# Eight experts' second product with its weights held and its 320 slots streamed, and the result turned back to rows one expert later

## The chip, the cores and the metric

One core of one Trainium2 chip. The metric is the time of one execution on the device in microseconds; 480.4 us is the median of three timed runs of the kernel before (480.07 to 480.57).

## What is computed

The program is a small network of two layers over 2048 tokens of 256 features: an mLSTM attention, a mixture of experts, a cross attention and three blocks of a quantized linear network. The change is in the mixture of experts. Each token goes to two of 8 experts, each expert takes at most 320 tokens (its slots), and

```python
C = int(CAP_FACTOR * S / E)              # 1.25 * 2048 / 8 = 320
h = jax.nn.relu(jnp.einsum('ecd,edh->ech', xin, w1) + b1[:, None, :])
out = jnp.einsum('ech,ehd->ecd', h, w2) + b2[:, None, :]
out = out * jnp.where(valid, tok_w, 0.0)[:, :, None]
final = jnp.zeros((S + 1, d), xf.dtype).at[idx.reshape(-1)].add(out.reshape(-1, d))[:S]
```

with d = 256, 1024 hidden features, everything in float32.

## The kernel before

It is written engine by engine; each engine runs its own list in order, and semaphores tie them. The words used below: PE multiplies, ACT, DVE and POOL work on tiles, SP issues loads and stores. The experts are computed one after the other, with every float32 operand split into a high and a low part (`_hi`, `_lo`), so that a product is three matmuls: hi x hi, hi x lo, lo x hi.

For expert e the parts are these. SP loads W1 and W2 into `w1_raw` and `w2_raw` (one buffer each) and the slots' rows into `xin` (two buffers). PE turns the slots with six transposes into banks 4 and 5 (`turn_slots`), ACT and DVE split them into `xT_hi` and `xT_lo`. PE's first product (`hidden`) has eight blocks f of 128 hidden features, six matmuls each, with W1 stationary and 320 slots moving, into banks 0 to 3. ACT applies bias and relu into a ring of four tiles `h_ring` (`hidden` on ACT, L743), DVE casts `h_hi` for six of the blocks (L1264), ACT for f = 3 and f = 7 (L747), and DVE subtracts `h_lo` (L1258); the relu of f waits for `h_lo` of f - 4. PE's second product (`results`) has three tiles of at most 128 slots, 24 matmuls each, with h stationary and 256 columns of W2 moving, into banks 6 and 7 in turn. So its result has slots on the partitions: DVE adds b2 (`result`, L1273, with `b2_row` holding b2 on all partitions) into `y_sb`, and SP stores the rows (`store_rows`) into `experts_dram`, out of which POOL later gathers.

W2 is split in two halves: ACT casts `w2_hi` (`w2_first`, L735; the first half once the last expert's second product has ended, the second after the relu of f = 1), POOL subtracts `w2_lo` (L493). W1 is cast by ACT (`w1_first`, L688) and subtracted by DVE (`w1_second`, L1154).

The order on PE, written out by hand: first product of e, turning the slots of e + 1, second product of e. On ACT: first half of W2, the relus with the second half of W2 after f = 1, the slots of e + 1, W1 of e + 1. On DVE: the hidden features, the slots of e + 1, W1 of e + 1 with the three additions of b2 between and after. On SP: W2 of e + 1, W1 of e + 2, slots of e + 2, store of e. Experts 2 to 5 run in a loop of two experts, the others are written out.

Of the kernel before, what the change touches and what calls it, by code (L numbers as in the profile page):

```python
# [12 lines left out]
P = 128  # L13
# [16 lines left out]
def mega_kernel(nc, x, ctx, igate_kernel, igate_bias, fgate_kernel, fgate_bias, gate_w, gate_b,  # L30
# [23 lines left out]
    with ExitStack() as stack:  # L54
# [12 lines left out]
        def sem(name):  # L67
# [25 lines left out]
        wT_lo = sb("wT_lo", [P, NL, DC, D], F32R)  # L93
        b2_row = sb("b2_row", [P, E, D])

# [16 lines left out]
            E * FC + (2 * NBLK + NL) * DC, E * FC + (2 * NBLK + NL) * DC + DC  # L112
        NROWS = BV + DC
        rows = sb("rows", [NROWS, P])
# [40 lines left out]
        def view(buf, at, *shape):  # L155
# [52 lines left out]
        y_sb = place("y_sb", mixed, [P, 2, MT, D])  # L208
        h_ring = place("h_ring", mixed + 8 * KB, [P, 4, CAP])
        H2 = FC // 2  # L210
        FIRST_BANK = (6, 7, 0, 1)
# [40 lines left out]
        ctx_in = [sem(f"ctx_in{g}") for g in range(NG)]  # L252
        gk_in, rows_in, router_in, attnw_in, ffnw_in, b2_in, biasrow_in = (
            sem(n) for n in ("gk_in", "rows_in", "router_in", "attnw_in", "ffnw_in", "b2_in", "biasrow_in"))
        q_in = sem("q_in")
# [34 lines left out]
        vtok_copied = sem("vtok_copied")  # L290
        xin_turned, xT_hi_ready, xT_lo_ready, h_done, relu_ready, y_done, y_ready = (
            sem(n) for n in ("xin_turned", "xT_hi_ready", "xT_lo_ready", "h_done", "relu_ready", "y_done", "y_ready"))

# [22 lines left out]
        def _(sp):  # L316
            xv = x.rearrange("t p d -> p t d")
            cv = ctx.rearrange("t p d -> p t d")
            for g in range(NG):
                sp.dma_start(xres[:, g * G:(g + 1) * G, :], xv[:, g * G:(g + 1) * G, :]).then_inc(x_in[g], 16)  # L320
                sp.dma_start(ctx_tok[:, g * G:(g + 1) * G, :], cv[:, g * G:(g + 1) * G, :]).then_inc(ctx_in[g], 16)
            for at, src in ((B1, b1), (GA, ln_gamma), (BE, ln_beta), (BI, biases)):
                n = src.shape[0] * src.shape[1] // P
                sp.dma_start(rows[at:at + n, :], src.rearrange("n (c p) -> (n c) p", p=P)).then_inc(rows_in, 16)
# [10 lines left out]
            sp.dma_start(wv_sb[:, :, :], Wv.rearrange("(c p) n -> p c n", p=P)).then_inc(attnw_in, 16)  # L335
            sp.dma_start(b2_row[:, :, :], b2.partition_broadcast(P)).then_inc(b2_in, 16)
            sp.dma_start(bias_row[:, :, :],
# [21 lines left out]
            def store_rows(e, j):  # L359
                rows_e = experts_dram[bass.ds(e * CAP, CAP), :]  # L360
                sp.wait_ge(y_ready, MT * e + MT)
                sp.dma_start(rows_e[0:(MT - 1) * P, :].rearrange("(m p) d -> p m d", p=P),
                             y_sb[:, j, 0:MT - 1, :]).then_inc(y_out[j], 16)
                sp.dma_start(rows_e[(MT - 1) * P:CAP, :], y_sb[0:MTAIL, j, MT - 1, :]).then_inc(y_out[j], 16)
# [16 lines left out]
            def expert(e, j, slots=True, w1_too=True, w2_too=True):  # L381
                if w2_too:
                    next_w2(e + 1)
                if w1_too:
                    next_w1(e + 2)
                if slots:
                    sp.wait_ge(xin_turned, DC * e + DC)
                    load_slots(e + 2, j)
                store_rows(e, j)

            with sp.Fori(0, E // 2 - 1) as k:
                for j in range(2):
                    expert(2 * k + j, j)
            expert(E - 2, 0, slots=False, w1_too=False)
            expert(E - 1, 1, slots=False, w1_too=False, w2_too=False)

# [176 lines left out]
        def _(act):  # L573
# [153 lines left out]
            def w2_first(e, k):  # L727
                act.wait_ge(w2_in, 16 * e + 16)
                if k == 0:
                    if isinstance(e, int) and e == 0:  # L730
                        act.wait_ge(logits_done, NB)
                    else:
                        act.wait_ge(y_done, MT * e)
                half = slice(k * H2, (k + 1) * H2)
                nc.scalar.copy(w2_hi[:, half, :], w2_raw[:, half, :]).then_inc(w2_hi_ready, 1)  # L735

            def hidden(e, j):
                act.wait_ge(b1_ready, e + 1)
                for f in range(FC):
# [8 lines left out]
                    if f == 1:  # L748
                        w2_first(e, 1)

            def expert(e, j, follows=True):
# [6 lines left out]
            slots_hi(0)  # L758
            expert(0, 0)
            expert(1, 1)  # L760
            with act.Fori(1, E // 2 - 1) as k:
                for j in range(2):
                    expert(2 * k + j, j)
            expert(E - 2, 0)
            expert(E - 1, 1, follows=False)

# [106 lines left out]
        def _(dve):  # L873
# [394 lines left out]

            def result(e, j, m):
                n = P if m < MT - 1 else MTAIL  # L1270
                dve.wait_ge(y_done, MT * e + (m + 1))
                bb = b2_row[0:n, bass.ds(e, 1), :].rearrange("p a d -> p (a d)")
                vec.tensor_tensor(y_sb[0:n, j, m, :], bank[6 + (MT * j + m) % 2][0:n, 0:D], bb, ALU.add).then_inc(y_ready, 1)  # L1273

            def expert(e, j, first=False, follows=True):
                hidden(e)
                if follows:
                    slots_lo(e + 1, 1 - j)
                    w1_second(e + 1, 0)
                if not first:  # L1280
                    dve.wait_ge(y_out[j], 16 * e - 16 * j)
                result(e, j, 0)
                if follows:
                    w1_second(e + 1, 1)
                result(e, j, 1)
                result(e, j, 2)

            dve.wait_ge(b2_in, 16)
            slots_lo(0, 0)
            expert(0, 0, first=True)  # L1290
            expert(1, 1, first=True)
            with dve.Fori(1, E // 2 - 1) as k:
                for j in range(2):
                    expert(2 * k + j, j)
            expert(E - 2, 0)

# [217 lines left out]
        def _(pe):  # L1514
# [57 lines left out]
            for k in range(2):  # L1572
                turn(bank[5][:, k * P:(k + 1) * P],
                     gates_tok[:, k * NH:(k + 1) * NH, :].rearrange("p h b -> p (h b)")).then_inc(gates_turned, 1)
            pe.wait_ge(rows_in, 96)
            turn(bank[6][:, 0:NROWS], rows[:, :], NROWS).then_inc(cols_turned, 1)
# [145 lines left out]
            def turn_slots(e, j, first=False):  # L1722
                pe.wait_ge(xin_in[j], 16 * e - 16 * j + 32)
                for c in range(DC):
                    if first:
                        pe.wait_ge(heads_copied, NB)
                    else:
                        pe.wait_ge(xT_lo_ready, DC * e - DC + (c + 1))
                    for m in range(MT):
                        n = P if m < MT - 1 else MTAIL  # L1730
# [3 lines left out]
            def hidden(e, j, first=False):  # L1734
                pe.wait_ge(w1_lo_ready, DC * e + DC)
                pe.wait_ge(xT_lo_ready, DC * e + DC)
                for f in range(FC):
# [6 lines left out]
                    for c in range(DC):  # L1744
                        mm(dst, w1_hi[:, c, fs], xT_hi[:, c, :], start=(c == 0), stop=False)  # L1745
                        mm(dst, w1_hi[:, c, fs], xT_lo[:, c, :], start=False, stop=False)  # L1746
                        ins = mm(dst, w1_lo[:, c, fs], xT_hi[:, c, :], start=False, stop=(c == DC - 1))  # L1747
                    ins.then_inc(h_done, 1)

            def results(e, j, first=False):  # L1750
                for m in range(MT):
                    n = P if m < MT - 1 else MTAIL
                    if first and m < 2:
                        pe.wait_ge(rank_read, NB // 2)
                    else:
                        pe.wait_ge(y_ready, MT * e + m - 1)
                    dst, ms = bank[6 + (MT * j + m) % 2][0:n, 0:D], slice(m * P, m * P + n)
                    for f in range(FC):
                        if m == 0:
                            pe.wait_ge(h_lo_ready, FC * e + (f + 1))  # L1760
                            pe.wait_ge(w2_lo_ready, 2 * e + (f // H2 + 1))
                        mm(dst, h_hi[:, f, ms], w2_hi[:, f, :], start=(f == 0), stop=False)  # L1762
                        mm(dst, h_hi[:, f, ms], w2_lo[:, f, :], start=False, stop=False)  # L1763
                        ins = mm(dst, h_lo[:, f, ms], w2_hi[:, f, :], start=False, stop=(f == FC - 1))  # L1764
                    ins.then_inc(y_done, 1)

            turn_slots(0, 0, True)
            hidden(0, 0, True)
            turn_slots(1, 1)
            results(0, 0, True)  # L1770
            hidden(1, 1)
            turn_slots(2, 0)
            results(1, 1)
            with pe.Fori(1, E // 2 - 1) as k:
                for j in range(2):
                    hidden(2 * k + j, j)
                    turn_slots(2 * k + (j + 1), 1 - j)
                    results(2 * k + j, j)
            for e in range(E - 2, E):
                hidden(e, e % 2)  # L1780
                if e + 1 < E:
                    turn_slots(e + 1, (e + 1) % 2)
                results(e, e % 2)

# [32 lines left out]
            def attn_values(n, c):  # L1817

                g, o = n // DC, n % DC
                if n == 0 and c == 0:  # L1820
                    pe.wait_ge(attnw_in, 32)
                    pe.wait_ge(y_ready, E * MT)
                elif c == 0:
# [9 lines left out]
            for i in range(NB + TO_NORM):  # L1833
# [9 lines left out]
                if 2 <= i < NB + 2:  # L1843
                    b = i - 2
                    pe.wait_ge(xn3T_copied, b + 1)
                    if b == 0:
                        pe.wait_ge(y_ready, E * MT)
                    else:
                        pe.wait_ge(vtok_copied, b)
# [9 lines left out]
                if 1 <= i <= NB:  # L1859
                    b = i - 1  # L1860
                    pe.wait_ge(xn3_ready, b + 1)
                    if b == 0:
                        pe.wait_ge(xT_lo_ready, E * DC)
                    else:
# [113 lines left out]
```

## Time and profile before

| | |
|---|---|
| timed runs | 480.07, 480.57, 480.40 us |
| profiled execution | 480.82 us, span 479.1 us |
| mean granted TensorE clock | 0.924 |
| busy: PE, DVE, ACT, POOL | 89%, 76%, 58%, 47% |
| experts, about | 167 to 306 us of the span |

All times are counted from the start of the span. Matmul durations in the timeline overlap; the starts tell the pace. Granted clock 1.00 is 2.4 GHz and 0.50 is 1.2 GHz. In a row of the timeline the bracket at the end is the time the engine was idle before it, and what released it.

### The profile page before, as it was taken

Reading aid. Unit: us, or ns where it says so; the run is one execution under the profiler, and the core shown is the slowest. Engines: PE = TensorE matmul, PEld = TensorE weight load, DVE = VectorE, ACT = ScalarE, POOL = GpSimd, SP = SyncE. Lnnn points to the kernel's source line nnn. Section 1 sums busy time; section 2 is a strip of 40 time slices with the busy share of each in tenths; the row PEclk is TensorE's granted clock in tenths of the full one; section 3 lists DMA queues with packets and bytes.
Section 4 is the critical chain, followed back from the end, with each engine's and each line's share of the span. In section 5 each row is a group of like instructions: output and inputs, shape, how many; then the busy total and the mean of one; then the engine's idle time right before and its main releaser. Section 6 shows DMA issues by size and latency. Waiting matters only on the chain.

```text
span 479.1 us, 8965 instructions
## 1 busy us (share of the span) xinstructions
PE 428.4 (89%) x2673; PEld 358.0 (75%) x2681; DVE 363.9 (76%) x1155; ACT 275.7 (58%) x685; POOL 224.7 (47%) x211
## 2 busy tenths in 40 slices
PE   1867999999998899999999999849998889989994
PEld 1644777777665589999999999637887678879773
DVE  5727689999955355977797698157999689989985
ACT  1647988888312164564474555006786377597680
POOL 5304244777855331243044124188885466656620
PEclk9996999999755579999999999969999899999999
DMA  9995000111000316264444620022110000000004
GB/s 261 238 392 202 1 1 2 56 51 44 27 21 23 108 59 212 89 216 160 154 166 151 220 90 28 29 87 70 38 27 2 1 0 3 1 0 0 0 32 145
DMA packets 34432, 40.79 MB, mean 85 GB/s; under 512 B 7631, under 2 KB 30183, under 8 KB 34265
## 3 DMA queue, kind: packets, MB, share of 16 engines
q1 hardware_dynamic: 29064, 32.41, 21.2%
q0 software_dynamic: 3728, 7.86, 4.9%
q8 instruction: 19, 0.31, 0.3%
q10 hardware_dynamic: 1600, 0.05, 0.2%
q14 instruction: 21, 0.16, 0.1%
HBM read 31.93 MB, written 11.53 MB: 91 GB/s over the span
## 4 chain that ended last, share of the span: by engine, by line
PE 61%; DVE 16%; issue 8%; ACT 6%; POOL 5%; DMA 2%; DVEq 1%; SPq 0%; ACTq 0%; POOLq 0%
PE bank L1518 8%; PE bank L1762 5%; PE bank L1763 5%; PE bank L1764 5%; PE bank L1745 4%; PE bank L1746 4%; PE bank L1747 4%; PE bank L1604 3%; PE bank L1677 3%; PE bank L1680 3%; PE bank L1619 3%; PE bank L1856 3%; PE bank L1825 2%; POOL small L462 2%; DVE yb L1402 2%
## 5 line engine op out<-in xcount | busy, mean ns | idle before, releaser
L493 POOL TENSOR_TENSOR w_lo<-w_raw,w_hi 128x1024 fp32r<-128x1024 f32 x16 | 38.9, 2449 | 95.8 <-ACT w_hi L735 95.8
L1762 PE MATMUL bank<-w_hi,h_hi 128*128 128x256 f32 (+1 forms) x192 | 55.2, 288 | 0.1
L1763 PE MATMUL bank<-w_lo,h_hi 128*128 128x256 f32 (+1 forms) x192 | 53.9, 281 | 0.0
L1764 PE MATMUL bank<-w_hi,h_lo 128*128 128x256 f32 (+1 forms) x192 | 53.9, 281 | 0.0
L1264 DVE CAST h_hi<-h_ring 128x320 fp32r<-128x320 f32 x48 | 44.6, 941 | 11.2 <-ACT h_ring L743 11.2
L1619 PEld LDWEIGHTS bank<-v_aug,scratch 128*128 128x128 f32 x256 | 33.9, 194 | 16.0 <-issue 11.2
L743 ACT ACTIVATE h_ring<-bank,b_cur 128x320 f32<-128x320 f32 x64 | 32.0, 526 | 22.4 <-DVE h_lo L1258 13.5
L508 POOL DMA_INDIRECT gath<-experts_dram,dest x32 | 33.1, 1035 | 22.4 <-DMA experts_dram<-y_sb 14.4
L519 POOL TENSOR_TENSOR hg_lo<-xnT,hg_hi 128x512 fp32r<-128x512 f32 x24 | 30.9, 1294 | 23.5 <-ACT hg_hi L774 23.5
L1745 PE MATMUL bank<-xT_hi,w_hi 128*128 128x320 f32 x128 | 40.6, 317 | 1.1 <-DVE xT_lo L1246 1.1
L462 POOL TENSOR_TENSOR small<-small,mhalf 128x8 f32<-128x8 f32 x16 | 26.6, 1665 | 31.0 <-DVE small L1049 30.9
L1746 PE MATMUL bank<-xT_lo,w_hi 128*128 128x320 f32 x128 | 40.4, 315 | 0.0
L1747 PE MATMUL bank<-xT_hi,w_lo 128*128 128x320 f32 x128 | 40.4, 315 | 0.0
L474 POOL DMA_INDIRECT slots_dram<-xn,dest x32 | 33.4, 1045 | 12.0 <-issue 7.8
L658 ACT ACTIVATE scratch<-bank,gT 128x128 f32<-128x128 f32 x128 | 36.2, 365 | 3.3 <-PE bank L1592 1.9
L735 ACT CAST w_hi<-w_raw 128x1024 fp32r<-128x1024 f32 x16 | 16.7, 1047 | 35.1 <-PE bank L1764 35.1
L1518 PE MATMUL bank<-ident,scratch 128*128 128x128 f32 x112 | 23.1, 302 | 14.3 <-DVE scratch L1345 7.8
L1604 PE MATMUL bank<-scratch,ctxT 128*128 128x512 f32 x64 | 34.4, 620 | 0.0
L1762 PEld LDWEIGHTS bank<-w_hi,h_hi 128*128 128x128 f32 (+1 forms) x192 | 33.0, 172 | 1.6 <-DVE h_lo L1258 0.9
L1763 PEld LDWEIGHTS bank<-w_lo,h_hi 128*128 128x128 f32 (+1 forms) x192 | 33.1, 172 | 0.0
L1764 PEld LDWEIGHTS bank<-w_hi,h_lo 128*128 128x128 f32 (+1 forms) x192 | 33.0, 172 | 0.0
L1619 PE MATMUL bank<-v_aug,scratch 128*128 128x33 f32 x256 | 31.8, 269 | 0.9 <-DVE scratch L965 0.9
(221 smaller groups left out, 1308.3 us busy)
## 6 DMA issues: line engine op xcount, KB each, us to landing
w_raw<-in_L_ffn_w SPq DMA_DIRECT2D x16, 1024.0 KB, 5.5
slots_dram<-zero_row POOLq DMA_DIRECT2D x1, 2560.0 KB, 15.8
xres<-in_x SPq DMA_DIRECT2D x4, 512.0 KB, 7.5
ctx_tok<-in_ctx SPq DMA_DIRECT2D x4, 512.0 KB, 8.3
xin<-slots_dram SPq DMA_DIRECT2D x8, 256.0 KB, 4.9
experts_dram<-y_sb SPq DMA_DIRECT2D x8, 256.0 KB, 3.1
wraw<-in_L_ffn_qweights SPq DMA_DIRECT2D x6, 256.0 KB, 9.5
out_x<-o_sb SPq DMA_DIRECT2D x3, 512.0 KB, 2.9
```

What stands on the lines that cost most here:

```text
L493: pool.tensor_tensor(w2_lo[:, half, :], w2_raw[:, half, :], w2_hi[:, half, :].bitcast(F32), ALU.subtract).then_inc(w2_lo_ready, 1)
L658: nc.scalar.activation(decay[:, u % 2, h, :], bank[u % 2][:, h * P:(h + 1) * P], ACT.Exp, bias=gT[:, col:col + 1]).then_inc(exp_done, 1)
L1264: vec.tensor_copy(h_hi[:, f, :], h_ring[:, f % 4, :]).then_inc(h_hi_dve, 1)
L1518: return pe.transpose(dst, src, ident[0:n, 0:n])
L1604: mm(bank[2 + u % 2][:, :], ctxT[:, u % 2, b * P:(b + 1) * P], qblk[:, u % 4, :, :].rearrange("p h i -> p (h i)"), start=True, stop=True). ...
L1619: ins = mm(bank[4 + b % 2][:, hh * HA:(hh + 1) * HA], cmat[:, u % 2, h, :], v_aug[:, b % 2, hh, :], start=True, stop=True)
L1745: mm(dst, w1_hi[:, c, fs], xT_hi[:, c, :], start=(c == 0), stop=False)
L1746: mm(dst, w1_hi[:, c, fs], xT_lo[:, c, :], start=False, stop=False)
L1747: ins = mm(dst, w1_lo[:, c, fs], xT_hi[:, c, :], start=False, stop=(c == DC - 1))
L1762: mm(dst, h_hi[:, f, ms], w2_hi[:, f, :], start=(f == 0), stop=False)
L1763: mm(dst, h_hi[:, f, ms], w2_lo[:, f, :], start=False, stop=False)
L1764: ins = mm(dst, h_lo[:, f, ms], w2_hi[:, f, :], start=False, stop=(f == FC - 1))
```

## The change

In the second product W2 becomes the stationary operand, in 128x128 blocks, and the 320 slots of `h_hi` and `h_lo` move: for each of the eight f and each half c of the 256 output features three matmuls of 320 columns, c = 0 into bank 6 and c = 1 into bank 7. The result has features on the partitions. DVE adds b2 as a value per partition (b2 now comes in with the other small vectors in `rows` and is turned with them into `cols`; the broadcast `b2_row` and its load go) into a new tile `yT_sb`. During the next expert's first product, after f = 3, PE turns `yT_sb` back with six transposes into banks 4 and 5 (`turn_rows`), and ACT copies the three row tiles into `y_sb` after the relus of f = 5, 6 and 7 (`rows_out`). SP stores the rows of e - 1 after it has issued the load of W2 of e + 1. The turning of slots into banks 4 and 5 waits for the copies (`row_ready`). The last expert is turned, copied and stored right after its second product. The loops over experts 2 to 5 are written out. The core of the diff:

```diff
-        b2_row = sb("b2_row", [P, E, D])
+        B2 = BV + DC
+        NROWS = B2 + E * DC
+        yT_sb = sb("yT_sb", [P, DC, CAP])
...
             def store_rows(e, j):
-                sp.wait_ge(y_ready, MT * e + MT)
+                sp.wait_ge(row_ready, MT * e + MT)
...
                 if w2_too:
                     next_w2(e + 1)
+                if e >= 1:
+                    store_rows(e - 1, 1 - j)
                 if w1_too:
                     next_w1(e + 2)
                 if slots:
                     sp.wait_ge(xin_turned, DC * e + DC)
                     load_slots(e + 2, j)
-                store_rows(e, j)
...
+            store_rows(E - 1, (E - 1) % 2)
...
                     if f == 1:
                         w2_first(e, 1)
+                    if f >= FC - MT and e >= 1:
+                        rows_out(e - 1, f - (FC - MT))
+
+            def rows_out(e, m):
+                if m == 0:
+                    act.wait_ge(y_turned, e + 1)
+                    if e >= 2:
+                        act.wait_ge(y_out[e % 2], 32 * (e // 2))
+                n = P if m < MT - 1 else MTAIL
+                at = m % 2 * D
+                nc.scalar.copy(y_sb[0:n, e % 2, m, :], bank[4 + m // 2][0:n, at:at + D]).then_inc(row_ready, 1)
...
-            def result(e, j, m):
-                n = P if m < MT - 1 else MTAIL
-                dve.wait_ge(y_done, MT * e + (m + 1))
-                bb = b2_row[0:n, bass.ds(e, 1), :].rearrange("p a d -> p (a d)")
-                vec.tensor_tensor(y_sb[0:n, j, m, :], bank[6 + (MT * j + m) % 2][0:n, 0:D], bb, ALU.add).then_inc(y_ready, 1)
+            def result(e, c):
+                dve.wait_ge(y_done, DC * e + (c + 1))
+                if e >= 1:
+                    dve.wait_ge(y_turned, e)
+                at = B2 + DC * e + c
+                vec.tensor_scalar(yT_sb[:, c, :], bank[6 + c][:, 0:CAP], cols[:, at:at + 1], None,
+                                  ALU.add).then_inc(yT_ready, 1)
...
                 if follows:
                     slots_lo(e + 1, 1 - j)
                     w1_second(e + 1, 0)
-                if not first:
-                    dve.wait_ge(y_out[j], 16 * e - 16 * j)
-                result(e, j, 0)
-                if follows:
                     w1_second(e + 1, 1)
-                result(e, j, 1)
-                result(e, j, 2)
+                for c in range(DC):
+                    result(e, c)
...
                         pe.wait_ge(xT_lo_ready, DC * e - DC + (c + 1))
+                        if c == 0 and e >= 2:
+                            pe.wait_ge(row_ready, MT * (e - 1))
...
+                    if f == 3 and e >= 1:
+                        turn_rows(e - 1)
+
+            def results(e):
+                if e == 0:
+                    pe.wait_ge(rank_read, NB // 2)
+                else:
+                    pe.wait_ge(yT_ready, DC * e)
+                for f in range(FC):
+                    pe.wait_ge(h_lo_ready, FC * e + (f + 1))
+                    pe.wait_ge(w2_lo_ready, 2 * e + (f // H2 + 1))
+                    for c in range(DC):
+                        dst, cs = bank[6 + c][:, 0:CAP], slice(c * P, (c + 1) * P)
+                        mm(dst, w2_hi[:, f, cs], h_hi[:, f, :], start=(f == 0), stop=False)
+                        mm(dst, w2_lo[:, f, cs], h_hi[:, f, :], start=False, stop=False)
+                        ins = mm(dst, w2_hi[:, f, cs], h_lo[:, f, :], start=False, stop=(f == FC - 1))
+                        if f == FC - 1:
+                            ins.then_inc(y_done, 1)
+
+            def turn_rows(e):
+                pe.wait_ge(yT_ready, DC * e + DC)
+                pe.wait_ge(xT_lo_ready, DC * min(e + 1, E - 1) + DC)
+                if e >= 1:
+                    pe.wait_ge(row_ready, MT * e)
                 for m in range(MT):
                     n = P if m < MT - 1 else MTAIL
...
+                    for c in range(DC):
+                        at = m % 2 * D + c * P
+                        ins = turn(bank[4 + m // 2][0:n, at:at + P], yT_sb[:, c, m * P:m * P + n])
+                ins.then_inc(y_turned, 1)
...
+            for e in range(E):
+                hidden(e, e % 2, e == 0)
                 if e + 1 < E:
                     turn_slots(e + 1, (e + 1) % 2)
-                results(e, e % 2)
+                results(e)
+            turn_rows(E - 1)
```

## Rows read from the trace of the kernel before

**Rows 1.** The page: busy time, share of the span and instructions of each engine.
```profile
PE 428.4 (89%) x2673; PEld 358.0 (75%) x2681; DVE 363.9 (76%) x1155; ACT 275.7 (58%) x685; POOL 224.7 (47%) x211
```

**Rows 2.** Chain of waits, 190 to 290 us: start, duration, what (slots' transposes).
```profile
195.61 0.99 PE bank L1518 x6
...
279.12 0.99 PE bank L1518 x6
```

**Rows 3.** Timeline of PE, one expert: start, duration, engine, line, operation, operands, count.
```profile
196.53 0.38 PE L1762 MATMUL bank<-w_hi,h_hi 128*128 128x256 f32 x1
...
205.12 0.31 PE L1745 MATMUL bank<-xT_hi,w_hi 128*128 128x320 f32 x1
...
212.16 1.15 PE L1518 MATMUL bank<-ident,xin 128*128 128x128 f32 x6
213.24 0.38 PE L1762 MATMUL bank<-w_hi,h_hi 128*128 128x256 f32 x1
```

**Rows 4.** Timeline of ACT from 205 us: W2's casts, relus, cast of f = 7, slots.
```profile
205.32 1.06 ACT L735 CAST w_hi<-w_raw 128x1024 fp32r<-128x1024 f32 x1 [4.74 <-PE bank L1764]
...
207.58 1.04 ACT L735 CAST w_hi<-w_raw 128x1024 fp32r<-128x1024 f32 x1
208.52 0.95 ACT L743 ACTIVATE h_ring<-bank,b_cur 128x320 f32<-128x320 f32 x2
...
212.00 2.21 ACT L743 ACTIVATE h_ring<-bank,b_cur 128x320 f32<-128x320 f32 x4 [2.04 <-DVE h_lo L1258]
214.23 0.46 ACT L747 CAST h_hi<-h_ring 128x320 fp32r<-128x320 f32 x1
214.60 0.75 ACT L725 CAST xT_hi<-bank 128x320 fp32r<-128x320 f32 x2
```

**Rows 5.** Timeline of POOL, the same expert.
```profile
206.45 4.87 POOL L493 TENSOR_TENSOR w_lo<-w_raw,w_hi 128x1024 fp32r<-128x1024 f32 x2 [11.79 <-ACT w_hi L735]
```

**Rows 6.** Timeline of DVE, the same expert.
```profile
206.83 4.67 DVE L1264 CAST h_hi<-h_ring 128x320 fp32r<-128x320 f32 x2 [1.10 <-ACT h_ring L743]
211.42 0.48 DVE L1258 TENSOR_TENSOR h_lo<-h_ring,h_hi 128x320 fp32r<-128x320 f32 x1
211.82 0.31 DVE L1264 CAST h_hi<-h_ring 128x320 fp32r<-128x320 f32 x1
```

**Rows 7.** Groups by form, 135 to 320 us: count, busy us, mean ns, idle before.
```profile
L1246 DVE TENSOR_TENSOR xT_lo<-bank,xT_hi 128x320 fp32r<-128x320 f32 x16 | 7.1, 476 | 0.3 <-ACT xT_hi L725 0.3
...
L815 ACT COPY xn3T<-bank 128x256 f32<-128x256 f32 x1 | 0.4, 372 | 7.5 <-PE bank L1518 7.5
```

**Rows 8.** Chain of waits, end of the experts.
```profile
297.49 0.39 PE bank L1762
...
305.83 0.43 DVE y_sb L1273
...
306.28 0.40 SPq L362
```

**Rows 9.** Timeline of SP: the load of W1.
```profile
202.63 0.37 SPq L345 DMA_DIRECT2D w_raw<-in_L_ffn_w  x1
```

**Rows 10.** Chain of waits, 38 to 42 us: the same DVE product twice.
```profile
38.82 0.60 DVE neg_lo L995
...
40.44 1.03 DVE neg_lo L995
```

**Rows 11.** Timeline of PE after 376 us: two pauses, in brackets.
```profile
378.75 0.67 PE L1518 MATMUL bank<-ident,scratch 128*128 128x128 f32 x2 [1.11 <-DVE scratch L1352]
...
388.29 1.09 PE L1518 MATMUL bank<-ident,zn 128*128 128x128 f32 x8 [1.61 <-ACT zn L836]
```

**Rows 12.** Windows: busy (count) PE, PEld, DVE, ACT, POOL; granted clock, DMA.
```profile
378.90:382.20 3.30, 3.30 (x16) 3.27 (x17) 1.56 (x8) 0.37 (x1) 0.70 (x1) 0.50 0.00 0
386.00:390.00 4.00, 1.77 (x14) 1.33 (x12) 3.47 (x14) 3.32 (x5) 3.59 (x5) 1.00 0.00 0
179.00:289.00 110.00, 110.00 (x837) 106.81 (x836) 84.85 (x146) 59.03 (x102) 29.23 (x12) 1.00 0.49 160
```

## What the change should do to the time

> **What bounds the kernel now.** I read four views in this order. The page shows PE busy for 89% of the span [rows 1]. The chain of waits, between 190 and 290 us, runs on PE alone: the six transposes that turn the next slots come back every 16.70 us ((279.12 - 195.61) / 5), so an expert is a period of 16.70 us and PE sets it [rows 2]. The timeline of PE splits that period: the second product from 196.53 to 205.12 (8.59 us for 72 products), the first from 205.12 to 212.16 (7.04 us for 48 products of 320 columns, 0.147 each), the transposes from 212.16 to 213.24 (1.08) [rows 3]. The durations that the rows give for one matmul (0.28 to 0.38) overlap and are no prices; starts are.
>
> The fourth view decides this case: ACT, DVE and POOL beside that period. Let T = 205.12 be the start of the first product of one expert. ACT casts the first half of W2 at 205.32 (T + 0.20) [rows 4], POOL subtracts both halves from 206.45 to 211.32 [rows 5], and two DVE casts of `h_hi` that normally take 0.31 take 4.67 together, from 206.83 to 211.50: they end when POOL ends [rows 6]. So the first `h_lo` is there at 211.90, and only then may ACT's relu of f = 4 go (a ring of four): 212.00, T + 6.88. The relus of f = 4 to 7 and the cast of f = 7 end at 214.69 [rows 4], which is 2.5 us after PE has finished the first product. Nobody on PE waits for it today, because the transposes and the first third of the second product need only what is early. That tail of ACT is what the change hooks PE to.
>
> **The change, part by part.** I count against the profiled execution: 480.82 us, span 479.1, so 1.7 around it; the median of the timed runs is 0.4 lower.
>
> *Second product.* 72 products go, 48 of 320 columns come. The same stationary and moving sizes run in the first product, 48 in 7.04 us [rows 3]. Gain on PE 8.59 - 7.04 = 1.55 us an expert. The six matmuls on each f also need `h_lo` of one f every 0.88 us rather than every 0.36.
>
> The Trainium skill, TensorE: Matmul & The Clock Gate, section Back-to-back issue gap, gives N/2.4 + 2.5 ns for a warm matmul: 109 ns for 256 columns and 136 for 320, a gain of 72 x 109 - 48 x 136 = 1.3 us where the starts in the trace give 1.55; by it the sum below would be 8 x 0.25 = 2 us higher.
>
> *Turning back.* Six transposes per expert after f = 3 of the next expert's first product: 0.99 us [rows 2] to 1.08 [rows 3], the same kind as the slots'. For experts 1 to 6 they lie in time that PE then waits anyhow (next point). For the last they do not.
>
> *New wait on PE.* `turn_slots(e + 1)` waits for `row_ready` of all three copies of expert e - 1, because both use banks 4 and 5. Those copies stand in ACT's order after the relus of f = 5, 6 and 7, the third also after the cast of f = 7. One copy of 128x256 out of PSUM takes 0.37 [rows 7], and successive ACT instructions overlap by about 0.1 (two relus of 0.53 in 0.95 [rows 4]), so 0.26 to 0.28 each. The first two partly fill gaps: the four relus need 1.8 and take 2.21. I place them one by one against the `h_lo` times and get the relu of f = 7 0.41 later (bounds 0.10, all gaps used, and 0.55, none). The cast then lets the next instruction go at 214.60 + 0.41 = 215.01, the third copy ends at 215.38, and with 0.05 for the semaphore and 0.14 for the weight load the first slot transpose starts at 215.57 instead of 212.16: 3.41 us later (3.1 to 3.7). Behind that wait PE has the transposes and the whole second product queued; behind the transposes wait `slots_hi`, W1's casts on ACT and `w1_second` on DVE, which end near T + 15 and are needed at the period's end.
>
> So the second product starts 3.41 later and is 1.55 shorter: the period becomes 16.70 + 1.86 = 18.56 us. It is closed by ACT's W2 cast (end of product) to POOL to DVE to ACT to PE, not by PE. PE idles some 2.3 us in it (first product and transposes back end at T + 8.1, next start T + 10.45). The wait applies to experts 1 to 6: 6 x 1.86 = +11.2 (9.3 to 12.9).
>
> *Ends.* Expert 0 has no such wait: -1.55. Expert 7 turns no slots: -1.55 + 0.99, and the five waits for `h_lo` in its second product (0.39 where 0.12 is normal [rows 8]) go, -1.3: together -1.9. After it the store waited for one DVE addition: 305.83 to 306.28 [rows 8]. Now DVE's addition on 128x320 (0.31, the cast [rows 6], to 0.48, the subtraction out of PSUM [rows 7]; I take 0.45), then PE 1.4 (six transposes, weight load, drain), then three ACT copies 0.95: 2.85 against 0.45, +2.4. The gathers hang on that store.
>
> *DVE.* Three additions of 0.42 become two of 0.45, from T + 0 to T + 0.65; the first cast comes at T + 1.7. Nothing waits. The second half of `w1_second` moves ahead of them: free.
>
> *SP.* The store is moved from the end of an expert to between the loads of W2 and W1 and waits until about T + 10.3. Behind it are W1 of e + 2 and the slots of e + 2: they wait for `w1_second` anyway (issued at 202.63, 2.5 before the period's end [rows 9]; T + 15 in the new period) and have a whole period to land. The W2 load stays ahead. Nil; 1 us or more an expert only if the store blocked past T + 15.
>
> *Start.* The 1 MB load of b2 (128 x 8 x 256 words) goes; W's codes land up to 3 us sooner, and POOL's unpacking of them, which today slows a DVE product on the path from 0.60 to 1.03 [rows 10], meets other DVE work. Gain or loss up to 0.6; I take 0. One small DMA and 16 columns in one transpose more: nothing. Unrolled loops: the periods in the looped experts equal the others, so nothing is won or lost.
>
> Sum with PE's clock as it is: -1.55 + 11.2 - 1.9 + 2.4 = +10.1, so 491.0.
>
> **The clock.** The stretch of the experts runs at 2.4 GHz (granted 1.00 from 179 to 289 us [rows 12]). The new pause of 2.3 us is flanked by transposes. What rows show: a pause of 1.61 ahead of 388.29 left the clock at 2.4 GHz; a pause of 1.11 ahead of 378.75 [rows 11] was followed by 1.2 GHz (granted 0.50) to 382.2 [rows 12]. So pauses shorter than 2.3 went both ways. Each fall costs what the 3.3 us at half clock from 378.9 cost: PE was busy all through [rows 12], so 1.65 us, and it would lie on the second product, which now closes the period. Six stalls bound it at 0 to 9.9 us; the new pause is longer than both and has transposes beside it, as the one ahead of 378.75 has, so I hold a fall for the likelier and take four: +6.6.
>
> **Rivals.** (1) *The clock holds in all or nearly all stalls.* 491. For it: the pause of 1.61; against: the one of 1.11. The Trainium skill, the same page, section Why this matters for your kernels, warns of pauses longer than this one; by it the clock holds. (2) *Faster: the hold on DVE breaks up.* POOL runs its two halves back to back only because ACT has the second half cast at 208.62, 0.24 before POOL's first ends (207.58 plus 1.04 [rows 4]). If that cast came over 0.3 later, DVE's two casts would slip in between, the relus would go some 2 us earlier, the pause would nearly vanish, and each expert would cost 16.70 - 1.55 + 1.0: total 480.8 - 1.55 - 7 x 0.55 + 2.4 - 1.3, about 476.5. Nothing ahead of that cast changes in ACT's order, so this is unlikely. (3) *The change doesn't do what it says*: 320-column products limited by loading weights. The first product speaks against it; it would add nothing to 491 but the 1.55 x 8 not gained: 503.
>
> **How the numbers follow.** Forecast (wait on the copies, clock falls in most stalls): 0.58, 494 to 502. Rival 1: 0.32, 489 to 494. Rival 2: 0.05. Rival 3 and an unknown: 0.05. The likeliest gives 491.0 + 6.6 = 497.6, and 0.4 less for the median: 497.2. The range takes in rival 1 with its low bound and six falls at most: 489 to 502. Faster by over 0.2% (about 1 us, what can be told from no change): 0.05; within: 0.02; slower: 0.93.
>
> **What would show it.** Right: a pause of PE just before the slot transposes of experts 2 to 7, released by ACT's copy into `y_sb`; period 18.6 or, with a fall, about 20.2; second product 7.04 us at full clock, its start at T + 11.5; granted clock under 1 in the stretch of the experts; POOL's hold unchanged. Wrong: no wait on those copies, or POOL's halves apart, or ACT's copies much shorter or longer than 0.37.

## The result, and the profile of the kernel after

The changed kernel takes 500.31 us (median of four runs, 499.27 to 500.56) against 480.49 (four runs of the kernel before on the same chip, 480.07 to 480.77): a ratio of 1.0409, 95% interval 1.0391 to 1.0427, so 19.8 us slower. The profiled execution has a span of 498.6 us at a mean granted clock of 0.906, where [rows 1] stood for 479.1 at 0.924.

The page of the kernel after, its busy times:

```profile
PE 429.8 (86%) x2537; PEld 358.6 (72%) x2537; DVE 364.3 (73%) x1147; ACT 282.9 (57%) x709; POOL 223.6 (45%) x211
```

PE has 136 instructions fewer than in [rows 1] and, in the second product, fewer columns to stream (48 x 320 against 72 x 256 an expert), and yet 1.4 us more busy time: it worked slower somewhere. ACT has gained the 24 copies. The timeline of PE for one expert (the third, e = 2; answers to [rows 3]) shows where the period went:

```profile
208.80 0.31 PE L1748 MATMUL bank<-xT_hi,w_hi 128*128 128x320 f32 x1
...
212.32 0.82 PE L1519 MATMUL bank<-ident,yT_sb 128*128 128x128 f32 x6
...
219.16 1.19 PE L1519 MATMUL bank<-ident,xin 128*128 128x128 f32 x6 [2.49 <-ACT y_sb L760]
220.27 0.42 PE L1766 MATMUL bank<-h_hi,w_hi 128*128 128x320 f32 x1
```

The first product starts at T = 208.80, the result of the expert before is turned back at 212.32, and then PE stands still for 2.49 us until ACT's copy into `y_sb` lets the slots' transposes go. The second product starts at T + 11.47; before it was T + 8.12 (213.24 - 205.12 in [rows 3]). The table of PE's waits has this as its largest entry: 15.3 us in six waits, the longest 2.8:

```profile
PE bank L1519 <- ACT y_sb L760: 15.3, 6, 2.8
```

The chain of waits for the same expert tells what the pause consists of:

```profile
210.56 4.66 DVE h_hi L1272 x2
215.22 0.40 DVE h_lo L1266
...
216.35 0.36 ACT h_ring L743
...
216.78 0.36 ACT y_sb L760
217.14 0.20 ACT h_ring L743
...
217.45 0.38 ACT y_sb L760
217.83 0.44 ACT h_ring L743
...
218.29 0.46 ACT h_hi L747
218.75 0.28 ACT y_sb L760
...
219.16 1.19 PE bank L1519 x6
```

Two DVE casts are held for 4.66 us (4.67 in [rows 6]) beside POOL's subtraction, which is unchanged in its turn (4.85 us here, 4.87 in [rows 5]). ACT's relus wait for them, the copies stand among the relus, and the third copy stands behind the cast of f = 7. None of this was on the chain before [rows 2].

The other part is the clock. Windows of the kernel after (columns as in [rows 12]), in the second products of experts 1, 2, 3 and 5, one window without a fall, and the stretch of experts 1 to 6:

```profile
200.90:203.30 2.40, 2.40 (x11) 2.40 (x10) 1.95 (x3) 1.65 (x2) 0.00 (x0) 0.50 0.00 0
...
221.40:223.60 2.20, 2.20 (x10) 2.20 (x10) 1.82 (x2) 1.29 (x2) 0.00 (x0) 0.50 0.00 0
242.00:244.00 2.00, 2.00 (x10) 2.00 (x9) 2.00 (x2) 0.86 (x1) 0.00 (x0) 0.50 0.00 0
...
280.10:285.60 5.50, 5.50 (x21) 5.50 (x22) 2.85 (x3) 2.23 (x3) 0.00 (x0) 0.50 0.16 15
256.00:268.00 12.00, 9.51 (x63) 8.80 (x62) 7.62 (x18) 5.93 (x13) 0.00 (x0) 1.00 0.55 177
...
183.00:310.00 127.00, 111.74 (x701) 107.22 (x700) 83.68 (x132) 63.57 (x118) 29.54 (x13) 0.93 0.40 131
```

The granted clock falls to 0.50 (1.2 GHz) in four of the six second products that follow the pause, for 3.41 us in experts 1, 2 and 3 and for 6.83 us in expert 5, where it has fallen already at the slots' transposes (278.74); in experts 4 and 6 it stays at 2.4 GHz after the same pause. From start to start of the first matmul the periods of experts 1 to 6 are 20.15, 20.16, 20.14, 18.61, 21.86 and 18.61 us; before they were 16.70 or 16.71.

### The profile page after: what moved, and what is told of

It reads as the page before. It is cut to its first block, busy times and chain, and to the rows that moved or that the text cites. A ratio compares the mean times of both kernels' runs of the same rounds, so it can differ in the third digit from the quotient of the medians.

```text
span 498.6 us, 8413 instructions
## 1 busy us (share of the span) xinstructions
PE 429.8 (86%) x2537; PEld 358.6 (72%) x2537; DVE 364.3 (73%) x1147; ACT 282.9 (57%) x709; POOL 223.6 (45%) x211
## 3 DMA queue, kind: packets, MB, share of 16 engines
q1 hardware_dynamic: 28952, 31.37, 19.8%
## 4 chain that ended last, share of the span: by engine, by line
PE 54%; DVE 20%; ACT 11%; issue 9%; POOL 3%; DMA 2%; DVEq 0%; SPq 0%; ACTq 0%; POOLq 0%
PE bank L1519 8%; DVE h_hi L1272 6%; PE bank L1766 5%; PE bank L1768 4%; PE bank L1767 4%; PE bank L1605 4%; PE bank L1620 3%; PE bank L1678 3%; PE bank L1681 3%; PE bank L1864 2%; PE bank L1593 2%; PE bank L1833 2%; DVE xnT L1439 2%; DVE yb L1403 2%; ACT h_ring L743 2%
## 5 line engine op out<-in xcount | busy, mean ns | idle before, releaser
L743 ACT ACTIVATE h_ring<-bank,b_cur 128x320 f32<-128x320 f32 x64 | 33.3, 533 | 22.2 <-DVE h_lo L1266 15.9
L1620 PEld LDWEIGHTS bank<-v_aug,scratch 128*128 128x128 f32 x256 | 33.3, 191 | 16.3 <-issue 11.4
L1766 PE MATMUL bank<-h_hi,w_hi 128*128 128x320 f32 x128 | 43.5, 340 | 0.0
L1767 PE MATMUL bank<-h_hi,w_lo 128*128 128x320 f32 x128 | 42.7, 333 | 0.0
L1768 PE MATMUL bank<-h_lo,w_hi 128*128 128x320 f32 x128 | 42.6, 333 | 0.0
L474 POOL DMA_INDIRECT slots_dram<-xn,dest x32 | 33.2, 1036 | 11.8 <-issue 7.8
L1519 PEld LDWEIGHTS bank<-ident,scratch 128*128 128x128 f32 x112 | 14.8, 153 | 23.8 <-DVE scratch L1346 10.4
L1282 DVE TENSOR_SCALAR yT_sb<-bank,cols 128x320 f32<-128x320 f32 x16 | 8.1, 547 | 32.0 <-PE bank L1768 32.0
L1797 PE MATMUL bank<-wT_hi,hg_hi 128*128 (+1 forms) x96 | 29.0, 302 | 1.2 <-POOL hg_lo L519 0.6
```

Source lines behind the costliest of these rows:

```text
L743: nc.scalar.activation(h_ring[:, f % 4, :], bank[f % 4][:, 0:CAP], ACT.Relu, bias=b1_cur[:, j, f:f + 1]).then_inc(relu_ready, 1)
L1519: return pe.transpose(dst, src, ident[0:n, 0:n])
L1620: ins = mm(bank[4 + b % 2][:, hh * HA:(hh + 1) * HA], cmat[:, u % 2, h, :], v_aug[:, b % 2, hh, :], start=True, stop=True)
L1766: mm(dst, w2_hi[:, f, cs], h_hi[:, f, :], start=(f == 0), stop=False)
L1767: mm(dst, w2_lo[:, f, cs], h_hi[:, f, :], start=False, stop=False)
L1768: ins = mm(dst, w2_hi[:, f, cs], h_lo[:, f, :], start=False, stop=(f == FC - 1))
```

## The experiments

The theory is the prediction's: PE waits for copies that stand behind ACT's delayed relus, and the pause then costs clock as well. The rivals: the pause is only POOL's hold on DVE; the product or the turning back is dearer than thought; the start has a share. Seven kernels ran, on two chips, each beside the kernel before. The runs of these chips scatter by some 4 to 6 us, and the mean granted clock with them (the kernel before took 474.97 us at 0.934 and 481.32 at 0.924), so the intervals are wide and the periods inside the profiles say more.

**Copies early.** The three copies go to ACT's list right behind the cast of f = 3, where ACT waits for DVE anyway.

```diff
-                    if f >= FC - MT and e >= 1:
-                        rows_out(e - 1, f - (FC - MT))
+                    if f == 3 and e >= 1:
+                        for m in range(MT):
+                            rows_out(e - 1, m)
```

> ACT copies the three row tiles right after its cast of f = 3, in the time in which it waits for the first low part, instead of after the relus of f = 5, 6 and 7; all else as in the changed kernel. Theory (PE waits for those copies because they stand behind the relus that POOL's hold delays): the pause of 2.5 us ahead of the slot transposes goes, the granted clock stays 1.00 in the experts, the period is 7.70 + 1.09 + 7.14 = 15.9 us, and the time is 500.3 - 24 = 476. Rival (the period is bound by the chain ACT, POOL, DVE itself, or by ACT's added work, wherever the copies stand): the period stays 18.6 or more, 492 to 500.

Measured: 475.84 us against 479.45, ratio 0.9932 (0.9889 to 0.9975): 0.7% faster than the kernel before, the interval clear of 1 but the step no larger than the scatter. Timeline of ACT, then chain of waits, of this kernel:

```profile
204.06 0.89 ACT L761 COPY y_sb<-bank 128x256 f32<-128x256 f32 x3
206.31 2.20 ACT L743 ACTIVATE h_ring<-bank,b_cur 128x320 f32<-128x320 f32 x4 [1.36 <-DVE h_lo L1267]
```

```profile
203.07 0.66 PE bank L1520 x6
...
207.25 0.99 PE bank L1520 x6
208.25 0.34 PE bank L1767
208.59 0.15 PE bank L1768
```

The copies take 0.89 us of a gap that ACT has (1.36 of it are left), the chain runs on PE alone as in [rows 2], and every period is 15.93 us. DVE is still held (4.66 us for its two casts, here too), so moving three copies within one list is enough to remove the whole wait. Turning back costs 0.66 us, the slots' transposes 0.99 as before.

**The pause filled.** Fifteen unused matmuls of 320 columns ahead of the slots' transposes of experts 1 to 6, so that PE works while it would wait.

```diff
                 hidden(e, e % 2, e == 0)
+                if 1 <= e < E - 1:
+                    for k in range(15):
+                        mm(bank[6][:, 0:CAP], wT_hi[:, 0, 0, 0:P], xT_hi[:, 0, :], start=True, stop=True)
```

> The changed kernel with 15 matmuls of 320 columns added on PE after the first product of experts 1 to 6; their result is used by nothing. They fill 2.2 of the 2.5 us in which PE waits for the copies. Theory (on top of the wait, falls of the clock cost some 8 us): the clock stays at 2.4 GHz, every period is 18.6 us, and the time falls by 7 to 8 to 492.5, though PE does more. Rival (the falls lie beside the path, the wait alone costs the 20 us): 500 as before, or more by the added matmuls.

Measured: 491.85 us against 479.45, ratio 1.0289 (1.0198 to 1.0380). The window of this kernel:

```profile
183.00:310.00 127.00, 124.85 (x844) 120.59 (x843) 90.10 (x143) 68.42 (x129) 33.97 (x14) 1.00 0.40 133
```

Granted 1.00 through all experts, where the kernel after had 0.93 in the same stretch, and periods of 18.62 or 18.63 us (18.91 for expert 5). The periods are those that the kernel after has without a fall, so the added matmuls lie inside the wait. Work without any use makes the expert stage faster than in the kernel after: what it takes away is the falls.

**No hold by POOL.** DVE subtracts `w2_lo` itself.

```diff
-            with pool.Fori(0, E) as e:
-                split_w2(e)
...
+                split_w2(0)
                 for f in range(FC):
...
+                    if f == 2:
+                        split_w2(1)
```

> The changed kernel with W2's subtraction moved from POOL to DVE (first half ahead of the first cast of h_hi, second half after the cast of f = 2), so that POOL holds nothing up. Theory (the copies are late because DVE's casts are held until POOL has finished): the relus of f = 4 to 7 follow PE, the third copy ends near T + 9.3 instead of T + 10.3, the pause shrinks to 1.0 to 1.5 us, the clock holds, period 17.2 to 17.6, 483 to 486. Rival (the copies themselves and ACT's relus are too long, the hold is no matter): pause and period unchanged, 498 to 501.

Measured: 489.15 us against 479.45, ratio 1.0223 (1.0132 to 1.0315); the time expected was too low. Timelines of this kernel, of DVE, of ACT, and of PE:

```profile
208.15 1.23 DVE L1270 TENSOR_TENSOR w_lo<-w_raw,w_hi 128x1024 fp32r<-128x1024 f32 x1 [0.56 <-ACT w_hi L733]
209.30 0.56 DVE L1277 CAST h_hi<-h_ring 128x320 fp32r<-128x320 f32 x2
```

```profile
214.71 0.53 ACT L741 ACTIVATE h_ring<-bank,b_cur 128x320 f32<-128x320 f32 x1
215.27 0.46 ACT L745 CAST h_hi<-h_ring 128x320 fp32r<-128x320 f32 x1
215.64 0.36 ACT L758 COPY y_sb<-bank 64x256 f32<-64x256 f32 x1
```

```profile
216.14 1.19 PE L1526 MATMUL bank<-ident,xin 128*128 128x128 f32 x6 [1.47 <-ACT y_sb L758]
```

The pair of casts takes 0.56 us instead of 4.66, so POOL's work beside them is what held them. (The Trainium skill, SBUF — State Buffer, section Who interferes with whom, describes such a hold between these two engines; these two numbers agree with it.) Yet the second product still starts at T + 10.44: 1.03 of the 3.35 us that it had lost come back, and a pause of 1.47 stays. With the relus on time, the third copy still stands behind the relu and the cast of f = 7, which need PE's last block, so here it ends 1.33 us after PE has finished (216.00 against 214.67). The period is 17.58 us, and two of the six pauses, of 1.5 us now, were followed by a fall (experts 1 and 3, 19.12 and 19.13 us). The pause and the period are those expected (1.0 to 1.5 and 17.2 to 17.6); what I had missed is the clock, which I had expected to hold: the two falls cost 1.54 us each, about 3 of the 3 to 6 us by which the time lies above 483 to 486. So the hold makes a part of the wait, and the order in ACT's list alone suffices for a pause.

**The product alone.** No turning back, no copies, and none of their waits; the rows stored are zeros, so the experts' share is missing from the output.

```diff
-                    if f >= FC - MT and e >= 1:
-                        rows_out(e - 1, f - (FC - MT))
...
-                    if f == 3 and e >= 1:
-                        turn_rows(e - 1)
...
-                        if c == 0 and e >= 2:
-                            pe.wait_ge(row_ready, MT * (e - 1))
```

> Only the second product with W2 held and the addition of b2: no transposes back and no copies; the stored rows are zeros, so the experts' share is missing from the output. Theory (the product by itself gains 1.55 us an expert on PE, and the loss is all in the return to rows): period 7.05 + 1.09 + 7.14 = 15.3, the clock holds, no end after the last expert, about 469.5. Rival (48 products of 320 columns gain nothing, or another engine closes the period): 16.7 or more, 479 or more.

Measured: 469.98 us against 479.45, ratio 0.9825 (0.9742 to 0.9908); all periods 15.27 us at granted 1.00. So the product itself gives 16.70 - 15.27 = 1.43 us an expert, and the 0.66 to the period of the early copies is the turning back.

From these periods, the time from the first product of expert 1 to that of expert 7 (six periods, profiled executions) can be split without a remainder:

| kernel | six periods, us | step |
|---|---|---|
| before | 100.23 | |
| product alone | 91.60 | -8.6: the product |
| copies early | 95.55 | +4.0: turning back |
| pause filled | 112.04 | +16.5: the wait for the copies |
| after | 119.53 | +7.5: the clock |

**The start.** In its profiled execution the changed kernel reaches the experts 1.15 us later (first product of expert 0 at 170.81, before 169.66), though the change leaves all large work ahead of them as it is but for one load. The timeline of the kernel after, POOL, then DVE, then PE:

```profile
35.81 4.44 POOL L454 TENSOR_SCALAR wdeq<-wraw 128x512 f32<-128x512 int32 x6 [16.05 <-DMA wraw<-in_L_ffn_qweights]
```

```profile
38.68 1.09 DVE L1003 TENSOR_TENSOR neg_hi<-gmax_hi,head_sel 128x512 fp32r<-128x512 f32 x1
39.69 1.09 DVE L1003 TENSOR_TENSOR neg_lo<-gmax_lo,head_sel 128x512 fp32r<-128x512 f32 x1
```

```profile
40.84 0.61 PE L1590 MATMUL bank<-causal_bf,ident_bf 128*128 128x512 bf16 x1 [3.76 <-DVE neg_lo L1003]
```

Without the load of b2 the codes land earlier and POOL unpacks from 35.81 instead of 38.74, now beside the first pair of DVE's products, which stands at 0.60 in the chain of [rows 10] and here at 1.01 and 1.03 in the chain, 1.09 in the timeline; PE starts its row maxima at 40.84 instead of 39.53 (40.67 with early copies, 40.89 with the pause filled). Two kernels with early copies test this: one holds POOL's unpacking back until the four products are done, one puts the load of b2 back (into memory that nothing else uses then).

```diff
             pool.wait_ge(q_in, 16 * NL)
+            pool.wait_ge(negmax_ready, 4)
```

> The kernel with early copies (e1), and POOL unpacks the quantized weights' codes only after DVE has made the four products for the first attention's row maxima. Theory (the first 1.1 us of the loss come from the start: without the 1 MB load of b2 the codes land 3 us sooner, POOL's unpacking runs beside those DVE products and PE's first row maximum starts at 40.8 instead of 39.5): the products take 0.60 each, PE starts the row maxima near 39.5 or before, and the time is about 1 us under e1, 475. Rival (the later start in the profile is the scatter of an execution): the start of the row maxima stays at 40.8, the time that of e1.

```diff
+        b2_row = place("b2_row", raw, [P, E, D])
...
+            sp.dma_start(b2_row[:, :, :], b2.partition_broadcast(P)).then_inc(attnw_in, 16)
...
+            sp.wait_ge(attnw_in, 48)
             load_w1(0)
```

> The kernel with early copies (e1), and the broadcast load of b2 put back at its old place in SP's list (into a tile that nothing uses). Theory (it is the missing load that moves POOL's unpacking): POOL starts unpacking near 38.7 again, the first two of the four DVE products take 0.60 each, PE's first row maximum starts near 39.5; the time at most 1 us under e1. Rival (the start moved for another reason, the added rows or their load): 35.8 and 40.8 as in the changed kernel.

Measured: 474.17 us (codes late, ratio 0.9900, 0.9847 to 0.9953) and 470.50 (load back, ratio 0.9857, 0.9788 to 0.9927), both against 478.73. Timeline of PE with the codes late, and of POOL and of PE with the load back:

```profile
38.71 0.61 PE L1592 MATMUL bank<-causal_bf,ident_bf 128*128 128x512 bf16 x1 [1.85 <-DVE neg_lo L1005]
```

```profile
39.73 3.92 POOL L457 TENSOR_SCALAR wdeq<-wraw 128x512 f32<-128x512 int32 x6 [19.82 <-DMA wraw<-in_L_ffn_qweights]
```

```profile
38.90 0.61 PE L1594 MATMUL bank<-causal_bf,ident_bf 128*128 128x512 bf16 x1 [1.85 <-DVE neg_lo L1007]
```

With the load back POOL starts at 39.73 and PE at 38.90, so the missing load is what moves POOL's work onto DVE's. Against the early copies alone (40.67) that is worth 1.8 to 2.0 us at this place.

None of this shows that the 1.15 us at the experts is what is left of it. Just ahead of the experts, and into expert 0, a long stretch runs at half clock, and its length differs between the kernels without the load although their instructions ahead of the experts are the same. A window inside that stretch, of the kernel after and then of the early copies:

```profile
128.60:176.30 47.70, 42.58 (x142) 29.37 (x141) 24.23 (x106) 13.22 (x28) 23.87 (x23) 0.50 0.15 51
```

```profile
133.10:170.50 37.40, 32.34 (x106) 22.39 (x106) 18.94 (x78) 9.46 (x20) 18.46 (x17) 0.50 0.18 60
```

The start of the first product of expert 0 in the timeline of PE, again of the kernel after and then of the early copies:

```profile
170.81 0.60 PE L1748 MATMUL bank<-xT_hi,w_hi 128*128 128x320 f32 x1 [1.09 <-DVE xT_lo L1254]
```

```profile
166.13 0.60 PE L1749 MATMUL bank<-xT_hi,w_hi 128*128 128x320 f32 x1 [1.09 <-DVE xT_lo L1255]
```

With the same late row maxima the early copies reach the experts 4.68 us sooner than the kernel after and 3.53 sooner than the kernel before. The other kernels without the load start their experts at 166.57 (pause filled), 170.68 (no hold by POOL) and 168.95 (product alone); with the codes late it is 166.28, no earlier than with the early copies alone, and with the load back 164.45. What the moved unpacking costs at the end is not settled: this scatter is larger, and the intervals of the three kernels with early copies overlap.

**The kernel before with the codes late** (the same added line) shows whether that edit is a gain by itself.

> The kernel before with the codes unpacked late as in e5. Theory: the last two of the four DVE products go from 0.81 and 1.03 to 0.60 each, a gain of at most 0.6 us ahead of the second half's row maxima and none ahead of the first: within 1 us of the kernel before. So what e5 gains over the kernel before is not owed to this edit. Rival: 1 us or more faster.

Measured: 479.10 us against 478.73, ratio 0.9988 (0.9944 to 1.0031): no change, so the gain of the early copies with late codes is not owed to that line. All three kernels with early copies beat both the kernel before and the kernel after.

## Why the prediction was right, and which step missed

The time lay 3.1 us above the forecast (500.3 against 497.2) and inside the range; sign and cause are those forecast; that it came so near owes something to the number of falls, which was a choice. By its steps:

*Second product.* Took 1.55, measured 1.43 to 1.45. I had taken the pace of the first product, which follows matmuls of its own kind. The second product follows transposes, and its first matmul takes 0.34 us in the chain where the next takes 0.15 (early copies, above). By the Trainium skill, TensorE: Matmul & The Clock Gate, section Back-to-back issue gap, the gain would have been 1.3: the measured one lies between the two estimates.

*Turning back.* Took 0.99 to 1.08 from the slots' transposes, measured 0.66. In experts 1 to 6 it is hidden in the wait, so this cost the forecast little, but it made the change look worth 0.5 us an expert where the early copies get 0.77 (16.70 - 15.93).

*The wait on PE.* Took 3.41 us later at the second product's start and a period of 18.56; measured 3.35 and 18.61. Placing the relus and copies one by one against the times of `h_lo` held: pause 2.49, T + 11.47. Without falls the six experts cost 11.4 us, where I had 11.2.

*The clock.* Took four falls of 1.65, 6.6 us; there were four, three of 1.53 (the product 8.53 instead of 7.00) and one, in expert 5, twice as long, that lengthened the product to 9.53 and, with some 0.3 us more of gaps on ACT and slower transposes, moved its start to T + 12.18. Together 7.9 (7.5 by the table above, which leaves ACT's 0.3 and the rounding out). The count was chosen between bounds of none and six, and its agreement is no proof of a rule. The Trainium skill, the same page, section Why this matters for your kernels, warns of longer pauses than these; here 1.2 GHz followed pauses of 2.5 us and of 1.5, and not after all of them, so the measurement decides against rival 1.

*Ends.* Expert 0: took -1.55, measured -0.89 (17.85 against 18.74 us). More of its first product lies at half clock (to 176.34, where before it ended at 174.01), and that product lasts 9.47 instead of 8.92 from first to last start. Expert 7: took -1.9, measured -2.29. The tail: took 2.85 from DVE's addition to the store's issue against 0.45; the chain of waits has 2.45:

```profile
323.16 0.55 DVE yT_sb L1282
...
323.76 0.89 PE bank L1519 x6
...
324.68 0.03 ACT y_sb L760
...
324.94 0.64 ACT y_sb L760 x2
...
325.61 0.36 SPq L363
```

Its parts: the DVE addition 0.55 where I had 0.31 to 0.48 (547 ns for one in the groups of the page; it is on the path only here), PE about 1.0 where I had 1.4 (323.71 to the first copy at 324.68), the copies 0.91 against 0.95. So PE's term is what made the forecast of the tail too long.

*DVE, SP.* Nothing waited for either, as forecast.

*Start.* This is the step that missed. I gave it "Gain or loss up to 0.6; I take 0". I had seen that POOL's unpacking slows a DVE product by 0.43 and that it would move, and bounded the cost by one such product; after the move it stood beside the first pair, which both slowed and which PE waits for, 1.8 to 2.0 us at the row maxima by the two kernels that undo it, and the stretch at half clock around it lasted from 32.98 to 46.63 instead of from 34.06 to 44.30. Where the next stretch at half clock begins, the kernel after is 1.7 late (DVE's addition into `lg`, at 127.94 against 126.24); 0.6 of that comes back, as less of that stretch lies ahead of the experts (42.26 us against 43.44), and 1.15 is left. So the local bound was wrong by a factor of three; how much of the 1.15 a further execution would show stays open, since the early copies with the same start are early at the experts and not late. In the sum of this one profile the 1.15, the 0.66 of expert 0 and the 1.3 of the longer fall in expert 5 make the forecast 3 us low; the other steps cancel within 0.4.

*Rivals.* Rival 1 (the clock holds) would have added 11.2 us over experts 1 to 6; with the pause filled, where no fall occurs, they take 11.8 more than before, and the falls add 7.5 to that. Its 491 and the 491.85 measured there agree more closely than the scatter allows one to read. Rival 2 (the hold breaks up by itself) did not occur; taking the hold away by hand gave only 1.03 of the 3.35 us, so its price was also too favourable. Rival 3 (weight loads limit the product) falls: from first to last of 48 starts 7.00 us, where the first product before took 6.89.

What stays open: why the same pause is followed by 1.2 GHz in some experts and not in others; what the extra gaps on ACT in expert 5 are; and why the stretch at half clock ahead of the experts is 47.8 us long in some kernels and 37.5 in others. Turning into banks of their own, which would cut the wait without moving a copy, was not tried.

## What to carry to other kernels

Before a result is handed to an engine that is off the critical path, follow that engine's list at that very point: three copies of 0.37 us, placed behind relus that were late anyway, cost 16.5 us over six experts, and in a gap of the same list, a few instructions earlier, nothing that the chain shows. A wait on a shared buffer hooks the engine that sets the pace to the whole chain ahead of it, and a pause there can be paid twice, once as a wait and once in the clock of what follows. And a load that is dropped can move what is queued behind it to an earlier time, as it did the codes and their unpacking here: ask what that work will then stand beside.

## What the hardware showed that I had not expected

Pauses of PE as short as 1.5 us were followed by 3.4 us at 1.2 GHz in two of six experts (no hold by POOL), pauses of 2.5 us in four of six, once for 6.8 us. Six fp32 transposes between matmuls cost 0.66 us on the chain, the slots' six 0.99 and the first matmul of the product behind them 0.34 (early copies); what makes that difference was not tried. DVE subtracts a 128x1024 half of W2 in 1.23 us, where POOL takes 2.4 (4.85 for two) and holds DVE's casts meanwhile. With the same instructions ahead of the experts, the half clock ahead of them lasted 47.8 us in two kernels (the kernel after, no hold by POOL) and 37.5 in two others (early copies, pause filled), whose experts began 4.1 to 4.7 us sooner than those of the first two; a difference in a stretch that no edit touches can so be larger than the step one is after, and only the parts of the profiles tell them apart.
